# A Perceiver block in one launch: the cross attention regrouped in pairs of tiles with a shorter pipeline, and project_out as three F32R products

## The edit

The query side goes in pairs of tiles (four `xT(j)` and `qk(j)` where there were eight and two), so scores can begin after the first pair. The pipeline has `NG + 3` iterations: within one iteration the tile's scores, exponentials, transposes and weighted sum are all done; `wv` is one behind, the norm's transpose two, the values three. The 257th key leaves TensorE: VectorE adds its term while it evicts the sum, and the division by the softmax sum moves into the residual's instruction. Loads are put in the order of need, some on the queue of ScalarE. The low parts of the value weights move from GpSimd to VectorE. `project(0, 0)` goes into the pipeline's last iterations on banks of its own; the weight sums of the feed-forward part go behind features 0 and 1. `project_out` becomes three F32R products, with both halves of yT copied by ScalarE and their low parts made by VectorE; GpSimd splits `wo` during the linear attention. TensorE gets 20 matmuls of ones before its first product, and four later. Cut to its core:

```diff
+        def load_last(eng, b, g0, g1):
+            eng.dma_start(cl[T * b:T * (b + 1), g0:g1, :], ctx[:, 2 * P, :].rearrange(
+                "(g b) d -> b g d", b=BG)[b:b + 1, g0:g1].broadcast_to([T, g1 - g0, D])
+                ).then_inc(ld_cl[g0 // 2], 16)
+
+        def qk_bank(j, m):
+            return (b7, b6)[m][:, 0:D] if j < 2 else b7[:, m * D:(m + 1) * D]
+
+        def proj_bank(s, t):
+            return (b5, b7)[t] if s == 0 else (b0, b1)[t][:]
...
-            for h in range(2):
-                sp.dma_start(res[:, HALF * h:HALF * (h + 1), :], x.rearrange("(g p) d -> p g d", p=P)[
-                    :, HALF * h:HALF * (h + 1), :]).then_inc(ld_x[h], 16)
-            sp.dma_start(xwq[:], xWq.rearrange("(c p) d -> p c d", p=P)).then_inc(ld_small, 16)
-            sp.dma_start(xwk[:], xWk.rearrange("(c p) d -> p c d", p=P)).then_inc(ld_small, 16)
-            sp.dma_start(bqk[:, 0, :], bq).then_inc(ld_small, 16)
-            sp.dma_start(bqk[:, 1, :], bk).then_inc(ld_small, 16)
-            sp.dma_start(ident[:], ident_d).then_inc(ld_c, 16)
+            def load_x(n, g0, g1):
+                sp.dma_start(res[:, g0:g1, :], x.rearrange("(g p) d -> p g d", p=P)[:, g0:g1, :]).then_inc(ld_x[n], 16)
+
+            load_x(0, 0, 2)
+            sp.dma_start(xwk[:], xWk.rearrange("(c p) d -> p c d", p=P)).then_inc(ld_m, 16)
+            load_x(1, 2, 4)
+            load_ctx(0)
+            sp.dma_start(cT[1][:], ctxT[:, BG:2 * BG, :].rearrange("(c p) b k -> p c b k", p=P)).then_inc(ld_cT[1], 16)
+            load_x(2, 4, NG)
+            sp.dma_start(cn[1][:], ctx[BG:2 * BG, 0:2 * P, :].rearrange("b (p c) d -> p b c d", c=2)
+                         ).then_inc(ld_cn[1], 16)
+            sp.dma_start(cT[2][:], ctxT[:, 2 * BG:3 * BG, :].rearrange("(c p) b k -> p c b k", p=P)
+                         ).then_inc(ld_cT[2], 16)
+            sp.dma_start(wv_raw[:], aWv.rearrange("(c p) n -> p c n", p=P)).then_inc(ld_wv, 16)
+            sp.dma_start(cn[2][:], ctx[2 * BG:3 * BG, 0:2 * P, :].rearrange("b (p c) d -> p b c d", c=2)
+                         ).then_inc(ld_cn[2], 16)
+            for b in range(BG):
...
-            sp.wait_ge(av_mm, NG)
+            sp.wait_ge(av_cp, NG)
...
+            for c in range(DC):
+                nc.gpsimd.tensor_tensor(xwv_lo[:, c], xwv[:, c], xwv_hi[:, c].bitcast(F32),
+                                        ALU.subtract).then_inc(split1, 1)
+            for g in range(3):
+                add_bias(g)
+            x_rstd(2)
...
+            def split_wo(k):
+                if k == 0:
+                    pool.wait_ge(ld_wo, 16)
+                at = slice(2 * k, 2 * k + 2)
+                nc.gpsimd.tensor_copy(wo_hi[:, at], wo[:, at]).then_inc(wo_split, 1)
+                pool.wait_ge(wo_split, 2 * k + 1)
+                nc.gpsimd.tensor_tensor(wo_lo[:, at], wo[:, at], wo_hi[:, at].bitcast(F32),
+                                        ALU.subtract).then_inc(wo_split, 1)
+
...
+                if s in (2, 4, 6, 8):
+                    split_wo(s // 2 - 1)
...
+            act.dma_start(xwq[:], xWq.rearrange("(c p) d -> p c d", p=P)).then_inc(ld_m, 16)
+            act.dma_start(bqk[:, 0, :], bq).then_inc(ld_bq, 16)
+            act.dma_start(ident[:], ident_d).then_inc(ld_ident, 16)
+            act.dma_start(bqk[:, 1, :], bk).then_inc(ld_bk, 16)
+            act.dma_start(xwv[:], xWvT.rearrange("(c p) d -> p c d", p=P)).then_inc(ld_xwv, 16)
+            for b in range(BG):
+                load_last(act, b, 0, 2)
...
+                if i == 1:
+                    weight_sum(0, w1_raw[:], w1q[:], ld_w1)
+                if i == 2:
+                    weight_sum(1, w2_raw[:], w2q[:], ld_w2)
...
             def yTc(g):
-                act.wait_ge(yT_mm, 2 * g + 1)
                 if g >= 2:
                     act.wait_ge(o_mm, g - 1)
-                copy(yT[g % 2][:, 0:4, :], b0[:]).then_inc(yT_a, 1)
+                for c in range(2):
+                    act.wait_ge(yT_mm, 2 * g + c + 1)
+                    copy(yT_hi[g % 2][:, 4 * c:4 * c + 4, :], (b0, b1)[c][:]).then_inc(yT_a, 1)
 
...
-                nc.vector.tensor_scalar(av[:], b4[:, 0:D], sm[:, 4, g:g + 1], None, ALU.mult).then_inc(av_cp, 1)
+                if g == 0 or g == 2:
+                    dve.wait_ge(ld_cl[g // 2], 16 * BG)
+                nc.vector.scalar_tensor_tensor(out=av[:], in0=cl[:, g, :], scalar=prob[g % 2][:, L - 1:L],
+                                               in1=b4[:, 0:D], op0=ALU.mult, op1=ALU.add).then_inc(av_cp, 1)
 
             def x1(g):
                 dve.wait_ge(wv_mm, g + 1)
-                dve.wait_ge(setup_pool, 3 + g)
-                nc.vector.tensor_tensor(res[:, g, :], b0[:, 0:D], res[:, g, :], ALU.add).then_inc(x1_cp, 1)
+                dve.wait_ge(res_b, g + 1)
+                nc.vector.scalar_tensor_tensor(out=res[:, g, :], in0=b0[:, 0:D], scalar=sm[:, 4, g:g + 1],
+                                               in1=res[:, g, :], op0=ALU.mult, op1=ALU.add).then_inc(x1_cp, 1)
...
-            def plastc(g):
+            def inverse_sum(g):
                 dve.wait_ge(sc_exp, g + 1)
-                if g >= 2:
-                    dve.wait_ge(pT_mm, g - 1)
-                nc.vector.tensor_scalar(plast[g % 2][:], seq_of[:], prob[g % 2][:, L - 1:L], None,
-                                        ALU.mult).then_inc(pl_cp, 1)
                 mark(nc.vector.reciprocal(sm[:, 4, g:g + 1], sm[:, 3, g:g + 1]))
...
+            def split_wv_low(hh, c):
+                dve.wait_ge(wv_h, hh + 1)
+                cols = slice(HALF_E * hh, HALF_E * (hh + 1))
+                nc.vector.tensor_tensor(wv_lo[:, c, cols], wv_raw[:, c, cols], wv_hi[:, c, cols].bitcast(F32),
+                                        ALU.subtract).then_inc(wv_l, 1)
+
+            for i in range(NG + 3):
+                if i == NG + 1:
+                    copies(0, 0)
                 if i < NG:
                     softmax_bias(i)
-                    plastc(i)
+                if 0 <= i - 1 < NG:
+                    avT(i - 1)
                 if 0 <= i - 2 < NG:
-                    x1(i - 2)
-                    dve.wait_ge(x1_cp, i - 1)
-                    stats(1, i - 2, i - 1)
-                    x2_norm(i - 2)
-                if i < HALF:
-                    t_dot(HALF + i)
-                    if i < HALF - 1:
-                        x_norm(HALF + i + 1)
-                    else:
-                        t_bias(1)
-                if i == HALF:
+                    nT(i - 2)
+                if i == 0:
+                    t_bias(1)
+                if i == 3:
+                    split_wv_low(1, 0)
+                    split_wv_low(1, 1)
+                if i == 4:
+                    x_norm(6)
+                    x_norm(7)
+                if i == 5:
+                    t_bias(3)
+                if i < NG:
+                    inverse_sum(i)
+                if 0 <= i - 1 < NG:
+                    settle()
+                    x1(i - 1)
+                    dve.wait_ge(x1_cp, i)
+                    stats(1, i - 1, i)
+                    x2_norm(i - 1)
+                if i == 2 or i == 4:
+                    xT((i + 2) // 2)
+                if i < NG:
+                    avc(i)
+                if i == 0:
+                    dve.wait_ge(ld_x[2], 16)
+                    stats(0, 4, 6)
+                if i == 1:
+                    x_norm(4)
+                    x_norm(5)
+                if i == 2:
+                    split_wv_low(0, 0)
+                    split_wv_low(0, 1)
+                if i == 3:
+                    t_bias(2)
+                    stats(0, 6, 8)
+                if i == 6:
+                    nc.vector.tensor_copy(identb[:], ident[:]).then_inc(id_cp, 1)
+                    dve.wait_ge(ld_c, 48)
                     split_features()
+                if i == NG + 1:
+                    copies(0, 1)
...
-                dve.wait_ge(yT_mm, 2 * g + 2)
                 if g >= 2:
                     dve.wait_ge(o_mm, g - 1)
-                nc.vector.tensor_copy(yT[g % 2][:, 4:8, :].rearrange("p c n -> p (c n)"), b1[:]).then_inc(yT_d, 1)
+                for c in range(2):
+                    dve.wait_ge(yT_a, 2 * g + c + 1)
+                    nc.vector.tensor_tensor(yT_lo[g % 2][:, 4 * c:4 * c + 4, :].rearrange("p c n -> p (c n)"),
+                                            (b0, b1)[c][:], yT_hi[g % 2][:, 4 * c:4 * c + 4, :].bitcast(F32).rearrange(
+                                                "p c n -> p (c n)"), ALU.subtract).then_inc(yT_d, 1)
...
+            pe.wait_ge(setup_pool, 1)
+            warm(20)
+            pe.wait_ge(ld_m, 32)
...
-                pe.transpose(b3[0:BG, 2 * P:3 * P], plast[g % 2][:], ident[:]).then_inc(pT_mm, 1)
...
-                pe.matmul(b4[:, 0:D], pTl[0:BG, :], cl[0:BG, g, :], start=True, stop=False, skip_group_check=True)
                 for c in range(2):
```

(143 more changed lines are left out.)

291 lines of the change are left out of this document (126 added, 165 removed).

## The computation

```python
# x: (32, 32, 256), ctx: (32, 257, 256), all float32
x = x + xattn(layernorm(x), ctx, ctx)
    # q = Q Wq^T + bq; k = K Wk^T + bk; v = V Wv^T + bv   (256 -> 256)
    # softmax(q k^T) v, per sequence: 32 queries, 257 keys, one head
x = x + attn(layernorm(x))
    # 16 heads of 64, FAVOR+ features phi = exp(x W_feat - |x|^2/2)/sqrt(128),
    # causal linear attention, then y @ Wo (1024 -> 256)
x = x + ffn(layernorm(x))
    # 256 -> 1024 -> 256, activations to int8 levels per row, weights to
    # -1/0/1 times mean|w| (a sum over each weight matrix), gelu between
```

## The kernel as it stood

| | us |
|---|---|
| median of 3 timed runs | 306.99 (304.04 to 348.58) |
| the profiled execution's own time | 302.64 |
| its span | 300.1 |
| PE busy | 262.3 (87%) |
| DVE busy | 169.3 (56%) |
| ACT busy | 140.0 (47%) |
| POOL busy | 127.4 (42%) |
| mean granted TensorE clock | 0.962 of full speed |

### Profiler output for the unedited kernel

One profiled execution on the slowest core, in us unless ns is written; L12 is line 12 of the kernel. 1 busy time (PEld: TensorE's weight loads), 2 busy tenths in 40 slices (PEclk: granted clock), 3 DMA queues, 4 the chain that ended last, 5 costly groups with the idle time before them and its releaser, 6 DMA issues.

```text
span 300.1 us, 6276 instructions
## 1 busy us (share of the span) xinstructions
PE 262.3 (87%) x2438; PEld 192.0 (64%) x2442; DVE 169.3 (56%) x440; ACT 140.0 (47%) x260; POOL 127.4 (42%) x124
## 2 busy tenths in 40 slices
PE   0867848899997979999999999999989899999753
PEld 0743425566665757777777777777768777888532
DVE  4664567665543254555555555555555558777740
ACT  1032404233333775555555555555543055666662
POOL 2150044111021254558585858585894024323320
PEclk9996859999999999999999999999999999999995
DMA  7999985475019201000001010100000000000011
GB/s 231 323 369 400 351 298 151 167 282 141 3 9 367 78 8 30 20 20 16 22 2 35 4 37 2 35 2 2 2 0 2 2 1 2 17 19 20 17 35 35
DMA packets 17487, 26.70 MB, mean 89 GB/s; under 512 B 1428, under 2 KB 10804, under 8 KB 17460
## 3 DMA queue, kind: packets, MB, share of 16 engines
q1 hardware_dynamic: 17460, 26.32, 25.9%
HBM read 25.27 MB, written 1.05 MB: 88 GB/s over the span
## 4 chain that ended last, share of the span: by engine, by line
PE 75%; DVE 8%; ACT 5%; issue 5%; POOL 2%; DMA 2%; SPq 1%; POOLq 0%; DVEq 0%; ACTq 0%
PE b L1023 15%; PE b L847 9%; PE b L1101 8%; PE b L849 7%; PE b L848 7%; PE b L1048 6%; PE b L1036 5%; PE b L903 3%; PE b L1079 2%; PE b L926 2%; DMA bqk<-in_bk 2%; PE b L1139 2%; PE b L1120 1%; PE b L923 1%; PE b L855 1%
## 5 line engine op out<-in xcount | busy, mean ns | idle before, releaser
L490 ACT ACTIVATE phi<-b 128x512 f32<-128x512 f32 x64 | 34.8, 595 | 42.2 <-PE b L1023 42.2
L336 POOL TENSOR_TENSOR sq_lo<-sq,sq_hi 128x512 fp32r<-128x512 f32 x32 | 40.8, 1286 | 30.9 <-ACT sq_hi L448 30.1
L707 DVE CAST x_hi<-b 128x512 fp32r<-128x512 f32 x32 | 22.1, 691 | 46.7 <-ACT sq_hi L448 46.7
L295 POOL TENSOR_TENSOR lnr<-lnv,mh 128x1 f32<-128x1 f32 x16 | 8.8, 550 | 77.0 <-DVE lnv L578 77.0
L1101 PE MATMUL b<-wo,yT 128*128 128x256 f32 x128 | 29.3, 382 | 1.5 <-ACT yT L387 1.2
L847 PE MATMUL b<-nT_lo,wp_hi 128*128 128x512 f32 x64 | 27.0, 421 | 0.8 <-DVE x_lo L709 0.8
L1101 PEld LDWEIGHTS b<-wo,yT 128*128 128x128 f32 x128 | 23.7, 190 | 5.7 <-ACT yT L387 1.4
L849 PE MATMUL b<-nT_hi,wp_hi 128*128 128x512 f32 x64 | 25.4, 396 | 0.0
L848 PE MATMUL b<-nT_hi,wp_lo 128*128 128x512 f32 x64 | 25.3, 395 | 0.0
L447 ACT ACTIVATE sq<-b 128x512 f32<-128x512 f32 x32 | 19.2, 599 | 12.3 <-PE b L849 12.3
L709 DVE TENSOR_TENSOR x_lo<-b,x_hi 128x512 fp32r<-128x512 f32 x32 | 22.1, 692 | 1.1
(11 more groups left out here) (143 smaller groups left out, 573.8 us busy)
## 6 DMA issues: line engine op xcount, KB each, us to landing
cT<-in_ctxT SPq DMA_DIRECT2D x8, 1028.0 KB, 8.6
cn<-in_ctx SPq DMA_DIRECT2D x8, 1024.0 KB, 6.8
res<-in_x SPq DMA_DIRECT2D x2, 512.0 KB, 4.1
wv_raw<-in_aWv SPq DMA_DIRECT2D x1, 1024.0 KB, 18.1
wp_raw<-in_aWq SPq DMA_DIRECT2D x8, 128.0 KB, 2.3
wp_raw<-in_aWk SPq DMA_DIRECT2D x8, 128.0 KB, 2.9
w_raw<-in_w1T SPq DMA_DIRECT2D x1, 1024.0 KB, 5.0
w_raw<-in_w2T SPq DMA_DIRECT2D x1, 1024.0 KB, 7.7
```

The lines of the kernel that those rows point to most:

```text
L336: nc.gpsimd.tensor_tensor(sq_lo[s % 2][t][:], sq[s % 2][t][:], sq_hi[s % 2][t][:].bitcast(F32), ALU.subtract).then_inc(sq_l, 1)
L490: nc.scalar.activation(phi[s % 2][t][a][:], (b2, b3)[a][:], ACT.Exp).then_inc(f_exp, 1)
L707: nc.vector.tensor_copy(x_hi[s % 2][t][:], (b0, b1)[t][:]).then_inc(x_h, 1)
```

## Measured

Faster: a run takes 4.8% less time than it did.

The changed kernel took 289.36 us (median of 4, 288.99 to 290.38), the kernel before 305.51 (median of 4, with one disturbed run of 348.58 among them, which lies outside the comparison; without it the median is 304.04). The ratio is 0.952, with a 95% interval of 0.9469 to 0.9571. The forecast was 282 us with a range of 274 to 292. The profiled executions are 302.64 us before and 289.39 after.

The account below looks back on a forecast made before the run. Loads and waits were taken to bound early cross attention, TensorE its later part and linear attention. Gains of 20 (cross attention) and 3 (project_out) less 1 (linear attention) took 303 us to 281; forecast 282, range 274 to 292.

Parts of the forecast that it names:

- the drain: Cross attention, from the last tile's scores to the next stage, 29.9 us before: forecast 6 us less.
- a shorter latency: Drain of cross attention: one iteration of latency goes, part of the 6 us there, with no size of its own.
- 1.9 us of weight sum leaving the chain: Drain of cross attention: the weight sum's 1.9 us leave the chain of waits, part of the 6 us there.
- project(0, 0) filling gaps: Drain of cross attention: project(0, 0) fills gaps, part of the 6 us there, with no size of its own.
- The start of the pipeline: Cross attention before the first scores: pairs of tiles and loads by need bring them from 20.47 to about 14.5 us.
- The full iterations: Cross attention between first scores and drain: 5 us less over the first four iterations, 3 from the 257th key and fewer waits.
- the loads hold the first iterations: First four iterations of cross attention: 19 MB of loads need 50 to 60 us, so they hardly shrink below 28.
- Linear attention: The stage after cross attention: TensorE stays full; more GpSimd work and weight sums moved to ScalarE lose 1 us.
- GpSimd's splits of `wo`: Linear attention: GpSimd gets about 2 us more in four steps, part of the 1 us counted as lost.
- a half idle ScalarE: Linear attention: the two weight sums go to ScalarE, called half idle, part of the 1 us counted as lost.
- project_out: Output projection: F32R products cut a tile from 3.46 to 2.9 us, 4.6 over eight; with added copies 3 counted.
- The strongest way to the other side: Denser chain: TensorE waits 2 us in eight iterations, loads delay the start, VectorE bounds the tail; 306 us (within 2%: 0.04).

## Afterwards

### Why the range held the time and the centre was 7 us too low

**The main cause of the gain is that TensorE has less to do and less to wait for in the drain of cross attention.** From the scores of the last tile to the first product of linear attention it took 29.9 us before and 19.8 after, 10 of the 15 us that cross attention gained. TensorE was busy there for 26.2 us before and 19.2 after, 7.0 less, and it waited 3.7 us before and 0.6 after, 3.1 less. By the diff and the spacing of the products the 7.0 are the values of one tile (twelve 512-wide products, 2.8), the value projection of one tile (0.7) and the weighted sum of one (1.0), which now fall into the iterations before, and two products of the 257th key (1.2), which left TensorE; the other 1.3 were not taken apart. One of these was isolated on the chip: with the values one iteration further behind again the drain took 22.6 us, 2.8 more, with twelve products more in it, while the scores of the last tile came only 0.2 us later, and the kernel took 291.1 us instead of 289.4. The other parts were not run one by one. The 3.7 us of waits before were 2.9 for the low parts of the norm (`nT_lo`) and 0.8 for a copy (`x_lo`).

The prediction had the drain at 6 us, from a shorter latency, 1.9 us of weight sum leaving the chain, and project(0, 0) filling gaps. The shorter latency was right in kind and too small: that one iteration less also takes work out of the drain was not counted. The weight sum was too dear: in the kernel before it stands on the chain, but TensorE waited only 0.8 us there, and with both sums put back, the first into the drain and the second behind it, the drain took 20.2 us instead of 19.8. Filling gaps was worth little: with project(0, 0) and project(1, 1) both behind the pipeline and ahead of the first exponents the drain took 21.1 us, 1.3 more, and still the kernel was 2.3 us faster (287.0), because the first three steps of linear attention took 24.2 us instead of 28.2. No run kept the early place and changed the order alone.

The banks of its own that project(0, 0) got account for at most 0.8 of these 10 us. With it directly ahead of project(1, 1), sharing two PSUM banks (PSUM is the memory that TensorE writes its results to) cost 4.8 us (291.8 beside 287.0): TensorE waited 2.6 us for squares and copies and came back at half clock. The kernel before shared them, too, but had the last tile's values between the two and waited 0.8 us, at full clock.

**The start of the pipeline** was forecast 6 us earlier and is 5.3 earlier (15.2 beside 20.5). The number held, for other reasons in part. It was put down to pairs of tiles and to loads in the order of need, but the product for the folded matrix, which waits for loads, starts at 7.9 us before and 8.0 after, so the order of loads did not bring that forward. It then takes 1.9 us instead of 3.6 behind the matmuls of ones, which the prediction did not count. The query product of the first scores is half as long (1.5 us instead of 2.9), which is the pairs, and three waits of 2.5 us in all ahead of the first scores are gone. No run took these apart.

**The full iterations** were forecast to give 8 us (5 over the first four, 3 over the rest) and gave none: from the scores of tile 0 to those of tile 7 it is 56.0 us beside 55.7. This is the step of the sum that failed most. It counted the products that leave and not those that move in, and it expected fewer waits. The change starts with half as much of the query product done, and the values, the value projection and the weighted sum of one tile more fall into this stretch. At the spacing that the traces show that is 1.4, 2.8, 0.7 and 1.0 us, 5.9 in all, against 3.7 of the 257th key (six tiles at 0.62) that left. Part of the drain's 10 us is this work, moved. The waits did not shrink either. Over the first four iterations TensorE was idle for 10.4 us in both kernels: before mostly for the evicted weighted sum (`av`, 7.7) and the 257th key (`plast`, 2.7), after for the context of tile 3 (4.1) and in eight short waits on other engines (6.3). Over the next three its idle time rose from 0.1 us to 1.5.

The prediction also said that the loads hold the first iterations. The loads do count up to tile 3: with three quarters of the context of tiles 3 to 7 not loaded this part took 21.1 us instead of 23.8, and the kernel 287.3 instead of 289.4. Behind tile 3 the DMA share fell from 0.74 to 0.20 and the time by 0.5 us only.

Summed over the whole of cross attention the forecast was 20 us and the trace shows 15. There the 8 us too many of the full iterations were half made up for by the 4 too few of the drain; without this luck the time, near 293 us, would have lain outside the range.

**Linear attention** was forecast to lose 1 us and lost 6 in its first three steps. Of the two reasons given, GpSimd's splits of `wo` cost nothing: the steady step is 7.8 us before, after, and without the splits. The weight sums did cost. What was missed is order in three queues. The weight sums, moved behind features 0 and 1, need a product of ones and scales, and that product lies in the bank that the attention products of step 3 write next. VectorE had the scales behind the copies of that step, which themselves waited for ScalarE behind the second sum. TensorE waited 2.1 us, came back at a granted clock of 0.66 in the following 5 us, and step 3 took 11.8 us instead of 7.9. Swapping scales and copies on VectorE, one line, gave 286.6 us; putting the sums back ahead of linear attention gave 285.75, 3.6 faster than the change. The prediction read "a half idle ScalarE" from an average and asked only whether the sums fit, not what waits behind them. The rest of the loss is in the first two steps, where exponents ahead of project(1, 1) waited 1.8 us for exponentials that stood behind squares, and project(2, 0) then ran at half clock in part.

Both waits, the one on the scales and the one on squares and copies with shared banks, keep a result from being overwritten before it is read: the attention products write all 512 columns of the bank in which the two columns of sums lie. The prices, 2.1 and 2.6 us, are those of the traces. The Trainium skill's page "PSUM — Partial Sum Buffer" (section "PSUM bank collisions raise a hardware error") says that two engines must not access one bank in the same quadrant at the same time, reads included, and not at different columns of it either. By that rule other columns of the same bank would not have saved the wait; no run here shows it.

**project_out** was forecast at 3 us, 4.6 from TensorE less what the added copies take back, and gives 3.4: with project_out alone put back to plain float32 the tail, from the last exponents on, was 77.0 us long instead of 73.6, and TensorE was busy for 65.7 us of it instead of 61.0, a difference of 4.7. The pitch of 0.12 us for a 256-wide F32R product, read from `wv`, carried over. The step was right in mechanism and in size; by the medians of whole runs (291.3 beside 289.4) it is 1.9, and the two executions differ in their early part.

**The strongest way to the other side**, TensorE waiting 2 us in each of the eight denser iterations, happened in small part. Over all eight iterations it waited 1.7 us for exponentials and transposed weights, the chain that was named. Another 5.8 went to the transposed sums, norms and their low parts (`av`, `avT_lo`, `nT_lo`), of which the kernel before had its own share.

So the sum was 20 less 1 plus 3, 22 us, and came out as 15 less 6 plus 3.4, about 12.5. The medians of timed runs are further apart, 14.7 us with the disturbed run left out (304.04 and 289.36), because the kernel before varies (302.75 to 306.99) and its profiled run was at the low end.

### What to carry to other kernels

When work is moved to another place, list for each engine what stands in its queue behind the moved piece, and which bank it will hold; a half idle engine says nothing of that. When a pipeline is shortened, write down the products in each stretch before and after: waits that seem to vanish may be filled with work that came from the drain. A product that starts the next stage deserves a bank that nobody still reads, or other work ahead of it: right behind the bank's last writer 2.6 us of wait cost 4.8, with twelve products of other work between it was 0.8 us of wait.

### What the runs showed of the hardware

A wait of TensorE can cost more than its length. After 2.6 us of wait eight 512-wide products came about 0.43 us apart instead of 0.23, and a wait of 1.8 us was followed by a stretch of the same kind. Four waits of 0.6 to 1.3 us in the drain of the kernel before were not: its granted clock there is 1.00. The section "What's actually happening" of the Trainium skill's page "TensorE: Matmul & The Clock Gate" states that an idle or cold array runs at 1.2 GHz and a busy one at 2.4. The traces agree, with pitches of 0.43 and 0.23 us.

Small pieces may slow the loads. The changed kernel reads the 257th key once for each of 32 partitions, 1 MB in pieces of 1 KB where it was 32 KB. A quarter of it goes through the queue of ScalarE, the rest through the queue of the big loads. The windows about the time of the other three quarters:

```profile
20.00:28.80 8.80, 6.00 (x78) 3.54 (x78) 5.74 (x20) 1.38 (x5) 1.95 (x3) 1.00 1.04 397
28.80:32.40 3.60, 2.12 (x11) 2.02 (x10) 1.79 (x8) 1.17 (x4) 0.00 (x0) 0.67 1.15 173
32.40:36.00 3.60, 1.99 (x21) 0.93 (x19) 1.39 (x5) 2.65 (x4) 0.55 (x1) 0.86 1.10 300
36.00:40.00 4.00, 1.03 (x12) 0.57 (x16) 2.28 (x4) 0.11 (x1) 0.00 (x0) 0.61 1.04 393
```

With all engines busy (share above 1.0 in every row) the rate falls from 397 to 173 GB/s for 3.6 us, just ahead of the 4.1 us wait for the context of tile 3. That these pieces are the reason is argued from their place in the queue, where the small loads of mask and features stand right behind them; no run took them away.
